# Decoder layer on eight cores: the bank of values and sums is transposed in place and read there; the order and form of the first loads are changed

## The edit

In `divide_by_sum` the bank is transposed into itself; the reciprocal and the multiply read it there, and the bank is released after the multiply instead of after the transpose. The buffers `pvT` are gone, and so are three waits of sequence 0 that guarded them. The first loads are issued in another order. The row constants are loaded as one word for each head (128x4) and broadcast by the ScalarE copy, where 128x4x128 words were loaded before. The task lists of the engines are the same.

```diff
-        rowf = sb("rowf", [P, HB, P])
+        rowf = sb("rowf", [P, HB])
...
-        pvT = {s: raw[s, {"A": "p", "B": "v"}[s]][:, :, :].rearrange("p k n -> p (k n)") for s in "AB"}
...
-            sp.dma_start(ident[:, :], c_ident).then_inc(sem("ident_in"), 16)
-            sp.dma_start(xt[:, 0, :], x[0]).then_inc(sem("x0_in"), 16)
-            load_weight(1)
             for r in BIAS_ROWS:
                 sp.dma_start(table_sb[r:r + BUCKETS, :], table).then_inc(sem("table_in"), 16)
                 sp.dma_start(bucket_sb[r:r + BUCKETS, :], c_bucket).then_inc(sem("table_in"), 16)
+            sp.dma_start(xt[:, 0, :], x[0]).then_inc(sem("x0_in"), 16)
+            sp.dma_start(ident[:, :], c_ident).then_inc(sem("ident_in"), 16)
             load_weight(0)
-            sp.dma_start(xt[:, 1, :], x[1]).then_inc(sem("x1_in"), 16)
             for dst, src in ((parity, c_parity), (bprow, bp_a)):
                 sp.dma_start(dst[:], src).then_inc(sem("consts_in"), 16)
...
+            sp.dma_start(rowf[:, :], c_row[:, :, 0], allow_slow_non_contiguous=True).then_inc(sem("row_in"), 16)
+            sp.dma_start(xt[:, 1, :], x[1]).then_inc(sem("x1_in"), 16)
+            load_weight(1)
+            sp.dma_start(ctxt[:, 0, :], ctx[0]).then_inc(sem("ctx0_in"), 16)
             load_weight(2)
-            sp.dma_start(ctxt[:, 0, :], ctx[0]).then_inc(sem("ctx0_in"), 16)
+            load_weight(3)
+            sp.dma_start(xt[:, 2:N, :], x[2:N].rearrange("b p d -> p b d")).then_inc(sem("x_in"), 16)
             load_batch(GATE, w_gate)
-            load_weight(3)
             for a, src in enumerate((w_gate, w_up)):
                 sp.dma_start(mlp[TAILS][:, a * D:(a + 1) * D], src[FULL * P:FF]).then_inc(sem(f"mlp_in{TAILS}"), 16)
-            sp.dma_start(xt[:, 2:N, :], x[2:N].rearrange("b p d -> p b d")).then_inc(sem("x_in"), 16)
             load_batch(UP, w_up)
-            sp.dma_start(rowf[:, :, :], c_row).then_inc(sem("row_in"), 16)
...
-                nc.scalar.activation(row[:, :, :], rowf[:, :, :], ACT.Copy).then_inc(sem("row_ready"), 1)
+                nc.scalar.activation(row[:, :, :], rowf[:, :].unsqueeze(2).to_broadcast([P, HB, P]), ACT.Copy).then_inc(sem("row_ready"), 1)
...
-                if b == 0 and s == "A":
-                    dve.wait_ge(sem("bp_hi"), 1)
-                    dve.wait_ge(sem("w2_lo"), 1)
                 if b == 0 and s == "B":
-                    dve.wait_ge(sem("w4_lo"), 1)
                     dve.wait_ge(sem("w5_lo"), 1)
-                nc.vector.transpose(pvT[s][:, :], work[n][:, :]).then_inc(sem(f"work{n}_free"), 1)
-                dve.wait_ge(sem(f"work{n}_free"), work_used(b, (s, "pv")) + 1)
-                tokens = pvT[s][:, :].rearrange("p (n w) -> p n w", w=32)
+                nc.vector.transpose(work[n][:, :], work[n][:, :]).then_inc(sem(f"{s}_turned"), 1)
+                dve.wait_ge(sem(f"{s}_turned"), b + 1)
+                tokens = work[n][:, :].rearrange("p (n w) -> p n w", w=32)
                 nc.vector.reciprocal(rsum[s][:, :], tokens[:, :, DH]).then_inc(sem(f"{s}_rsum"), 1)
                 dve.wait_ge(sem(f"{s}_rsum"), b + 1)
                 nc.vector.tensor_tensor(rows[s][:, :].rearrange("p (n w) -> p n w", w=DH), tokens[:, :, 0:DH],
-                                        rsum[s][:, :].unsqueeze(2).to_broadcast([P, H, DH]), ALU.mult).then_inc(sem(f"{s}_rows"), 1)
-                dve.wait_ge(sem(f"{s}_rows"), b + 1)
+                                        rsum[s][:, :].unsqueeze(2).to_broadcast([P, H, DH]), ALU.mult).then_inc(sem(f"work{n}_free"), 1)
+                dve.wait_ge(sem(f"work{n}_free"), work_used(b, (s, "pv")) + 1)
```

## What the kernel has to compute

```python
x = x + _L0_attn_ref(_layernorm(x), W_attn, b_attn, W_proj, b_proj, bias_table)
x = x + _L0_xattn_ref(_layernorm(x), ctx_1024, ctx_1024, mask, Wq, Wk, Wv, Wo)
x = x + _L0_ffn_ref(_layernorm(x), w_gate, w_up, w_down)

# in both attentions
att = softmax(q @ k.T * scale + bias_or_mask, axis=-1)
y = einsum('bhts,bhsd->bhtd', att, v)
```

## Baseline

| what | value |
|---|---|
| time, median of 3 (lowest, highest) | 244.01 us (243.13, 244.17) |
| the profiled execution: its time, its span | 244.59 us, 242.8 us |
| spans of the 8 cores | 239.8 to 242.8 us |
| busy: TensorE, VectorE, ScalarE, GpSimd | 201.3 us (83%), 199.6 us (82%), 161.9 us (67%), 149.2 us (61%) |
| chain that ended last, by engine | TensorE 27%, VectorE 26%, ScalarE 15%, GpSimd 15%, issue 10%, DMA 3% |
| of that, line 1343 (the multiply by the reciprocals) | 2% in stage B, 2% in stage A |
| ScalarE waiting for `att_B` of line 1348, in total | 10.4 us in 5 waits, the longest 4.3 |
| DMA: queue of loads and stores | 14,998 packets, 10.93 MB, 17.3% of 16 engines' span |

### Profiler output for the unedited kernel

One profiled execution on the slowest core, in us unless ns is written; L12 is line 12 of the kernel. 1 busy time (PEld: TensorE's weight loads), 2 busy tenths in 40 slices (PEclk: granted clock), 3 DMA queues, 4 the chain that ended last, 5 costly groups with the idle time before them and its releaser, 6 DMA issues.

```text
span 242.8 us, 7968 instructions; the slowest of 8 cores (239.8 to 242.8 us)
## 1 busy us (share of the span) xinstructions
PE 201.3 (83%) x3166; PEld 134.1 (55%) x3166; DVE 199.6 (82%) x409; ACT 161.9 (67%) x380; POOL 149.2 (61%) x229
## 2 busy tenths in 40 slices
PE   0479879799869979988999899989999879793964
PEld 0458447466536847654677565755664646461542
DVE  1676999999995797898699967995989997987594
ACT  3696999587967856996659766755396937445140
POOL 6354793899988385549452942592569784475400
PEclk9999999999997997999999999999999999996799
DMA  4899983124100000000000000000000000000001
GB/s 90 220 245 298 289 173 81 47 63 101 46 0 3 3 4 0 3 4 3 3 22 3 4 3 0 28 0 3 24 1 4 3 0 3 0 24 0 22 1 65
DMA packets 15034, 11.43 MB, mean 47 GB/s; under 512 B 5843, under 2 KB 14100, under 8 KB 14998
## 3 DMA queue, kind: packets, MB, share of 16 engines
q1 hardware_dynamic: 14998, 10.93, 17.3%
HBM read 7.25 MB, written 1.05 MB: 34 GB/s over the span
## 4 chain that ended last, share of the span: by engine, by line
PE 27%; DVE 26%; ACT 15%; POOL 15%; issue 10%; DMA 3%; SPq 1%; ACTq 0%; POOLq 0%; DVEq 0%
ACT probs L795 5%; PE work L1913 4%; DMA xt<-x 3%; DVE negmax_B L1324 3%; PE work L1758 2%; DVE negmax_A L1324 2%; PE work L1782 2%; POOL mlp L449 2%; DVE raw_p_B L1343 2%; PE work L1917 2%; POOL mlp L446 2%; PE score L1877 2%; PE work L1739 2%; DVE rows_A L1343 2%; PE score L1913 1%
## 5 line engine op out<-in xcount | busy, mean ns | idle before, releaser
L795 ACT ACTIVATE probs<-score 128x512 f32<-128x512 f32 x64 | 34.9, 608 | 1.7 <-PE score L1877 1.6
L1324 DVE TENSOR_REDUCE negmax_A<-score 128x8 bf16<-128x1024 f32 x16 | 18.9, 1215 | 2.6 <-PE score L1830 2.4
L1913 PE MATMUL work<-wgu,biasT 128*128 128x512 f16 (+1 forms) x84 | 20.2, 362 | 0.8 <-DVE bias_q L1304 0.8
L1324 DVE TENSOR_REDUCE negmax_B<-score 128x8 bf16<-128x1024 f32 x16 | 19.0, 1211 | 0.8 <-PE score L1830 0.8
L446 POOL TENSOR_TENSOR biasT<-biasT 128x256 f32<-128x256 f32 x7 | 5.1, 727 | 17.3 <-DVE biasT L1262 17.3
L513 POOL TENSOR_TENSOR qm_A<-qs_L,qm_A 128x256 f16<-128x256 f32 x16 | 11.3, 728 | 6.3 <-ACT qs_L L764 6.3
L446 POOL TENSOR_TENSOR mlp<-mlp 128x704 f32<-128x704 f32 x7 | 12.0, 1711 | 5.0 <-ACT mlp L729 4.8
L1937 PE MATMUL work<-wd,bias_q 128*128 128x256 f16 x96 | 12.2, 273 | 2.8 <-ACT bias_q L748 1.6
L748 ACT ACTIVATE bias_q<-work 128x256 f16<-128x256 f32 (+1 forms) x16 | 7.8, 493 | 9.7 <-PE work L1923 9.6
L788 ACT ACTIVATE biasT<-work 128x256 f32<-128x256 f32 (+1 forms) x21 | 7.7, 365 | 9.2 <-PE work L1917 9.2
L1304 DVE SCALAR_TENSOR_TENSOR bias_q<-work,bias_q 128x512 f16<-128x512 f32 (+1 forms) x16 | 8.7, 554 | 6.0 <-ACT bias_q L748 5.8
(11 more groups left out here) (256 smaller groups left out, 684.4 us busy)
## 6 DMA issues: line engine op xcount, KB each, us to landing
bias_rows<-biasT SPq DMA_DIRECT2D x16, 64.0 KB, 3.7
raw_qk<-raw_v_A SPq DMA_DIRECT2D x16, 64.0 KB, 2.2
out<-outt SPq DMA_DIRECT2D x8, 128.0 KB, 1.7
ctxt<-ctx SPq DMA_DIRECT2D x1, 896.0 KB, 15.2
xt<-x SPq DMA_DIRECT2D x1, 768.0 KB, 11.3
mlp<-w_down SPq DMA_DIRECT2D x1, 704.0 KB, 10.4
mlp<-w_gate SPq DMA_DIRECT2D x1, 640.0 KB, 8.8
mlp<-w_up SPq DMA_DIRECT2D x1, 640.0 KB, 11.0
```

The costliest lines, as they stand in the source:

```text
L795: nc.scalar.activation(probs[:, k % SLOTS, :], score[p], ACT.Exp).then_inc(sem("probs"), 1)
L1324: nc.vector.tensor_reduce(negmax[OF[s]][b % 2][:, 2 * pair:2 * pair + 2, 0:HB], two.rearrange("p (b h t) -> p b h t", b=2, h=HB), AX_X, AL ...
L1913: nc.tensor.matmul(out2, xqT[b % 2][:, 0, k, :], wgu[:, wx, k, :, c0:c1], start=(k + wx == 0), stop=False)
```

## Measured

Faster: a run takes 0.73% less time than it did.

The changed kernel takes 241.83 us (median of 17 runs, 241.06 to 244.38) against 244.08 us (17 runs). The ratio is 0.9927, with a 95% interval of 0.9902 to 0.9953: faster by 0.7%, or about 1.8 us. The point forecast was 243.0 us. Ratios, and the differences in us that stand with them, leave out slow executions, such as one of 252.0 us before, while a median is over all runs, so that the two can differ by some tenths of a us.

The account below looks back on a forecast made before the run. An in-order start paced by ScalarE and loads bounds the first 40 us; later no single engine does. 244.0 + 4.0 (late start) − 5.5 (attention) + 0.5 (bank held) = 243.0 us, range 239.2 to 247.0.

Parts of the forecast that it names:

- the same two terms: Start: late value weight, 4.0 us lost; attention: multiply no longer held, 5.5 us credited, less 0.5 for holding the bank.
- The multiply is held by GpSimd: Attention: the multiply by reciprocals, 0.43 us of work, averages near 1.0 beside GpSimd; reading values from the accumulator bank avoids this.
- The credit for it, 5.5 us less 0.5 for holding the bank longer: Attention: shorter multiplies and less ScalarE waiting give back 5.5 us; later bank release costs perhaps 0.5 us.
- the 9 us foreseen: Attention multiplies: reading values from the accumulator bank removes some 9 us of VectorE time.
- The 0.5 us charged for holding the bank longer: Attention: bank held about 0.8 us longer, costing perhaps 0.5 us in all, since nobody waited for its release.
- The late start costs 4 us and is not made up: Start: ScalarE's later value-weight split costs 4 us, passed on to the first scores; little idle time gives back.
- a forecast of about 12: Start: ScalarE begins splitting the self-attention value weight at about 12 us, against 5.80 before.
- the step that charged the 4 us to the value weight alone: Start: value weight moves from third to fifteenth issue, delaying ScalarE's second task; 4 us charged.
- the loads that come earlier help nothing: Start: earlier row constants and other loads gain nothing, because ScalarE reached them late and did not wait.
- The forecast's strongest way to 246.5 us: Start and attention: late weight not made up, only 2 us come back; chance of slower by over 0.5%: 0.32.

## Review

### Why the prediction was right in its outcome and where its steps missed

**The main cause of the outcome.** Two effects of opposite sign. With the attention part of the change alone the kernel took 237.08 us against 244.79 (ratio 0.9692, 7.5 us faster). With the new loads and row constants alone it took 249.3 us (ratio 1.0192, 4.7 us slower). Together they would leave 2.8 us; the whole change measured 0.7%, or 1.8 us (241.83 us against 244.08), and with the intervals of the runs the 1 us between is not shown to be real. So the main cause is that a multiply on VectorE no longer waits for GpSimd, and most of what this gives is lost again because two loads that the start needs come later. The forecast had the same two terms with the same signs, 5.0 us gained and 4.0 us lost. That 243.0 us lay near 241.83 is in part luck: the gain was 2.5 us too small and the loss 0.7 us too small, which partly cancel, and the whole gave 1 us less than its parts.

**The multiply is held by GpSimd: right.** The forecast read it from one multiply of 3.07 us beside a GpSimd operation, and from a spread of 0.42 to 3.07 us in one form of instruction. Before, 13 of the 16 multiplies of the slowest core began while a GpSimd operation was running, and each ended 0.27 to 0.29 us after that operation; one that began 0.06 us ahead of GpSimd took 0.43 us. With its values in PSUM (the memory of the accumulator banks), all 16 take 0.42 us. With the values left in SBUF (the main on-chip memory) and only the reciprocals put into PSUM, all 16 take 0.42 us too, and the kernel takes 237.16 us. The Trainium skill says it on the page "SBUF — State Buffer", section "Who interferes with whom": a VectorE instruction with two SBUF inputs contends with a GpSimd instruction that reads SBUF, the one that issues second blocks, and with one SBUF input there is no contention. The trace agrees in all three points, with the numbers just given.

**The credit for it, 5.5 us less 0.5 for holding the bank longer: the term that was mis-sized.** It measured 7.5 us. VectorE's busy time fell by 9.7 us, much as the 9 us foreseen. What the forecast lacked is TensorE's clock. Between 66 and 100 us the mean granted clock was 0.90 or 0.95 on seven of eight cores. It fell in two places, one right behind the longest hold, which left TensorE 2.98 us of work in 5 us, and one near 85 to 95 us, where the multiplies on the slowest core took 0.95 and 0.52 us. On the one core that kept the full clock there, 171.5 us passed between the first and the last multiply; on the others 173.4 to 174.5; after the change 166.3, with full clock on all eight in that part. So about 5.2 us of the gain in this stretch (171.5 − 166.3) are holds, close to the credit, and 2 to 3 us more are clock. That split rests on one such core before and one with the loads changed alone (171.4 us). That the holds bring the loss of clock is shown by what comes and goes with them: in that part no core lost clock with all holds gone, and in one traced execution with the one long hold put back three of eight did, in the first place alone. That it is TensorE's idle time that does it is not shown: the core that kept its clock had been as idle (2.99 us of work in 5), and no run took the idle time away and kept the hold. Putting the one long hold back by itself cost about 3.0 us, of which 2.6 are the hold's own; its share of clock is not told apart from the scatter of the runs. The 0.5 us charged for holding the bank longer did not show: TensorE waited for its release once in the whole kernel, for 0.4 us.

**The late start costs 4 us and is not made up: the size was right, the cause only half.** The first multiply came 3.9 us later on the median core (5.7 us from the slowest core before to the slowest after, which is what the time goes by), and with the loads alone the kernel lost 4.7 us, with no part of the shift absorbed (174.1 us between the first and last multiply against 174.2). ScalarE started on the value weight at 10.5 to 14.0 us, for a forecast of about 12. But the step that charged the 4 us to the value weight alone failed. With that weight issued seventh and all else of the change kept, the kernel still took 241.39 us, because VectorE then waited 3.2 to 4.6 us for the gate weights of the MLP. The diff had moved these behind 1.28 MB of other loads (a cross-attention weight and six sequences), and they landed near 22 us instead of 17. With both put early it took 238.0 us. The forecast said that the loads that come earlier help nothing, and this held; it did not ask which other load comes later. Whether the value weight alone, with the gate weights early, would cost the whole 4 us stays open. The forecast's strongest way to 246.5 us had two halves: that the late weight is not made up, which came true, and that only 2 us of the attention part come back, where 7.5 us did.

**The small loads first and the one-word row constants** made no difference that can be measured: with the two late loads repaired the kernel had a ratio of 0.9736 (0.9689 to 0.9784), with none of the new loads 0.9692 (0.9655 to 0.9728).

**A term that the forecast did not have:** the last 31 us became about 0.8 us longer in the changed kernel and about 0.7 us with the attention part alone. The length goes with the clock: a core takes 30.2 to 30.3 us there at a mean clock of 0.94, and 31.6 to 32.0 us at 0.87 or 0.88, where six of eight cores are after the change and none was before. That the clock is what moved is read from this match of length and clock, core by core; why it is lower there stays open, as no run was made on it.

### What to carry to other kernels

Where one form of VectorE instruction has a minimum of 0.42 us and a maximum of 3 in the same kernel, and both its inputs lie in SBUF, look at what GpSimd was doing when it began; moving either input to PSUM, here even 16 numbers per partition, removes the hold. When loads are reordered, list for every engine the first task that needs each load that became later, not only the first one in the list: one late load can hide another, and repairing it alone then shows nothing. And measure the parts of a change apart: this one kept about a quarter of what its better half was worth (1.8 of 7.5 us).

### What the runs showed of the hardware that was not expected

- A held multiply ends a fixed 0.27 to 0.29 us after GpSimd's operation (13 of 13 on the slowest core before), while an unheld one takes 0.42 us in all. The trace counts the hold as busy time: 16.0 us of busy time for 16 multiplies became 6.8 us.
- The landing of one load differs much by core when it is issued into a burst: ScalarE could start on the value weight at 5.4 to 6.7 us when it was the third issue, and at 10.5 to 14.0 us when it was the fifteenth, though each core issues the same list and this load at the same time (1.6 us, and 7.3 to 7.5 us).
- The stretch between the first and the last multiply was 166.2 to 166.4 us on every core that kept the full clock through it without a hold: 35 of 40 cores in five kernels. The other five had a clock of 0.83 to 0.86 from 190 to 200 us and took 167.8 to 168.1. So a difference of 2 us in it on one core can be read as the clock's.
